# Routed slots: whole slots first, left-over rows last in four 128-row slots

**Profiler page.** One profiled execution on the slowest core, in us unless ns is written; L12 is line 12 of the kernel. 1 busy time (PEld: TensorE's weight loads), 2 busy tenths in 40 slices (PEclk: granted clock), 3 DMA queues, 4 the chain that ended last, 5 costly groups with the idle time before them and its releaser, 6 DMA issues.

```text
span 309.3 us, 7379 instructions
## 1 busy us (share of the span) xinstructions
PE 294.7 (95%) x2164; PEld 258.4 (84%) x2165; DVE 206.2 (67%) x768; ACT 176.9 (57%) x331; POOL 159.4 (52%) x184
## 2 busy tenths in 40 slices
PE   1999989999999999999999999999999999999996
PEld 1566767778779776888889999999999999988885
DVE  4656789776757768495854666666666666546876
ACT  2697478747855364733234777777777777433230
POOL 6200306657646575747640177777777777760000
PEclk9999999999999999999999999999999999999999
DMA  7922125101111110101332233333333331008972
GB/s 195 334 74 73 35 70 172 55 9 52 38 43 33 39 45 26 63 19 54 114 119 55 54 103 103 99 100 104 113 89 93 102 98 61 29 3 229 293 226 69
DMA packets 32086, 28.48 MB, mean 92 GB/s; under 512 B 3991, under 2 KB 28704, under 8 KB 32064
## 3 DMA queue, kind: packets, MB, share of 16 engines
q1 hardware_dynamic: 27520, 19.73, 23.1%
q0 software_dynamic: 4544, 8.47, 8.2%
HBM read 15.63 MB, written 13.47 MB: 94 GB/s over the span
## 4 chain that ended last, share of the span: by engine, by line
PE 87%; DVE 6%; ACT 3%; DMA 2%; POOL 1%; issue 1%; SPq 0%; DVEq 0%
PE ps L1128 11%; PE ps L915 11%; PE ps L917 11%; PE ps L916 11%; PE ps L1064 9%; PE ps L979 9%; PE ps L952 7%; PE ps L966 5%; PE ps L1107 3%; PE ps L1000 3%; PE ps L934 2%; ACT prob L427 2%; PE ps L938 2%; DMA smalls<-small 2%; DVE nmax L608 1%; PE ps L930 1%
## 5 line engine op out<-in xcount | busy, mean ns | idle before, releaser
L390 POOL DMA_INDIRECT ybuf<-yrow,yid x78 | 77.1, 989 | 41.3 <-DVE yrow L844 21.3
L369 POOL DMA_INDIRECT xbuf<-xrow,pos x64 | 63.4, 990 | 21.0 <-issue 18.0
L834 DVE TENSOR_TENSOR ehid<-esil,ps 128x512 f32<-128x512 f32 x39 | 26.8, 687 | 33.8 <-ACT esil L536 33.7
L915 PE MATMUL ps<-gT_hi,w_slot 128*128 128x256 f32 x156 | 47.2, 303 | 0.1
L501 ACT ACTIVATE sil<-ps 128x512 f32<-128x512 f32 x32 | 19.1, 598 | 47.0 <-PE ps L917 46.9
L917 PE MATMUL ps<-gT_hi,w_slot 128*128 128x256 f32 x156 | 43.9, 282 | 0.0
L916 PE MATMUL ps<-gT_lo,w_slot 128*128 128x256 f32 x156 | 43.9, 281 | 0.0
L1128 PE MATMUL ps<-w_dn,ehid 128*128 x312 | 41.3, 275 | 0.2 <-issue 0.2
L547 ACT ACTIVATE w_slot<-w_parts 128x1024 fp32r x39 | 41.0, 1052 | 0.4 <-issue 0.4
L536 ACT ACTIVATE esil<-ps 128x512 f32<-128x512 f32 x39 | 23.3, 597 | 28.5 <-PE ps L917 27.2
L1128 PEld LDWEIGHTS ps<-w_dn,ehid 128*128 128x128 f32 x312 | 38.3, 192 | 0.5 <-issue 0.4
(11 more groups left out here) (140 smaller groups left out, 574.0 us busy)
## 6 DMA issues: line engine op xcount, KB each, us to landing
xg<-xbuf SPq DMA_DIRECT2D x39, 130.0 KB
raw<-wall SPq DMA_DIRECT2D x10, 256.0 KB, 2.8
xrow<-ybuf SPq DMA_DIRECT2D x8, 256.0 KB, 5.4
xbuf<-padrow SPq DMA_DIRECT2D x15, 130.0 KB, 2.9
out<-x_all SPq DMA_DIRECT2D x7, 256.0 KB, 4.2
x_all<-x SPq DMA_DIRECT2D x3, 512.0 KB, 7.2
w_dn<-wall SPq DMA_DIRECT2D x1, 1280.0 KB, 8.3
ybuf<-yrow,yid POOLq DMA_INDIRECT x78, 2.3
```

The lines of the kernel that those rows point to most:

```text
L369: pl.indirect_dma_start(out=xbuf, out_offset=bass.IndirectOffsetOnAxis(ap=pos[:, g, n:n + 1], axis=0), in_=xrow[k][b % 2][:, tile, :], in_ ...
L390: pl.indirect_dma_start(out=ybuf, out_offset=bass.IndirectOffsetOnAxis(ap=yid[q][:, k:k + 1], axis=0), in_=yrow[q][:, k, :], in_offset=Non ...
L915: pe.matmul(dst, a_lo, b_hi, start=True, stop=False)
```

**Timings so far.**

| what | value |
|---|---|
| time, median of 3 runs | 311.74 us (311.44 to 312.01) |
| profiled execution | 311.09 us, span 309.3 us |
| TensorE matmul (PE) busy | 294.7 us, 95% of the span |
| VectorE (DVE) busy | 206.2 us, 67% |
| ScalarE (ACT) busy | 176.9 us, 57% |
| GpSimd (POOL) busy | 159.4 us, 52% |
| chain that ended last | PE 87%, DVE 6%, ACT 3%, DMA 2%, POOL 1% |
| clock granted to TensorE | full speed in all 40 slices |

**Reference program.**

```python
def _L0_ffn_ref(x, router_w, expert_bias, w1, w3, w2, sw1, sw3, sw2):
    E, NSH, TOPK = (8, 2, 2)
    def _ffn(x, w1, w2, w3):
        return jax.nn.silu(x @ w1.T) * (x @ w3.T) @ w2.T
    xf = x.reshape(-1, d)                     # 4096 tokens of 128
    shared = sum of _ffn over the NSH shared experts
    logits = xf @ router_w.T + expert_bias
    rw, sel = jax.lax.top_k(logits, TOPK)
    rw = jax.nn.softmax(rw, axis=-1)
    ...
    out = sum over the E experts of combine[:, e] * _ffn(xf, w1[e], w2[e], w3[e])
    return out + shared
x = x + attention(layernorm(x))               # causal, 4 sequences of 1024, C = 128
x = x + _L0_ffn_ref(layernorm(x), ...)        # hidden size 256
```

**Patch.** The 39 slots are taken in another order. Each expert's count is cut into whole slots of 256 rows and a left-over. The whole slots of all experts come first, then the left-overs, one slot per expert, sorted by their size, the largest first. In the last four slots only the first 128 rows are loaded, transposed, multiplied and scattered: with eight left-overs in falling order, an assertion states that those there have at most 128 rows. The loop has eight turns in place of nine, and seven slots stand after it. The tables of starts and experts take more small VectorE instructions and are worked out in four parts instead of three, in other places between the gate products of the shared experts.

```diff
+    HALVES = 4
-    TURNS = -(-SLOTS // 4)
+    TURNS = (SLOTS - HALVES) // 4
+    for s in range(SLOTS - HALVES, SLOTS):
+        assert all(KTOP * NTOK - R * (s - k + 1) <= k * R // 2 for k in range(1, E + 1))
...
+        def tiles_of(i, off):
+            return 1 if off >= SLOTS - HALVES else 2
+        def blocks(a, n):
+            return a.rearrange("p (m r) -> p m r", m=2)[:, :, 0:n * P]
...
-                sp.dma_start(xg[q][:], slot_dram(bass.ds(r, R))).then_inc(s_xg[q], 16)
+                sp.dma_start(xg[q % 4][:, 0:n, :], slot_dram(bass.ds(r, n * P), n)).then_inc(s_xg[q % 4], 16)
...
-                for k in range(2):
+                for k in range(tiles_of(i, off)):
                     pl.indirect_dma_start(out=ybuf, ...
...
-                act.activation(esil[par][:], bank(slot_banks(par)[0]), ACT.Silu).then_inc(S["esilu"], 1)
+                act.activation(blocks(esil[par][:], n), blocks(bank(slot_banks(par)[0]), n), ACT.Silu).then_inc(S["esilu"], 1)
...
+            def left_order():
+                own.link(ve.scalar_tensor_tensor(out=left[:], in0=left[:], scalar=float(E), in1=iota_e[0:1, :], op0=ALU.mult, op1=ALU.add))
+                own.link(ve.max(big[:], left[:]))
...             (four more instructions on 1x8)
+            def left_rows():
+                own.link(ve.tensor_tensor(t64[:], iota8(E), big[:].unsqueeze(2).broadcast_to([1, E, E]), ALU.is_equal))
...             (seven more on 1x8 to 1x64)
+                own.link(ve.tensor_tensor(past[:, :, E:2 * E], iota8(SLOTS), slot_k[:].unsqueeze(2).broadcast_to([1, SLOTS, E]),
+                                          ALU.is_equal))
...
             for g in range(2, NB):
                 mul(g, 0)
                 if g == 2:
-                    slot_rows()
+                    left_order()
                 mul(g, 1)
+                if g == 2:
+                    left_rows()
+                if g == 3:
+                    step_table()
                 add_shared(g - 1)
                 if g + 1 < NB:
                     x2_rest(g + 1)
                 mul(g, 2)
                 if g == 2:
-                    step_table()
+                    slot_rows()
                 mul(g, 3)
...
             def x_transpose(i, off):
-                for t in range(2):
+                for t in range(tiles_of(i, off)):
...             def e_up(i, off):
                 for m in range(4):
-                    last = product(bank(slot_banks(par)[m // 2], R, m % 2 * R), w_slot[par][:, m, 0, :], w_slot[par][:, m, 1, :],
-                                   gT_hi[par][:], gT_lo[par][:])
+                    n = tiles_of(i, off) * P
+                    last = product(bank(slot_banks(par)[m // 2], n, m % 2 * R), w_slot[par][:, m, 0, :], w_slot[par][:, m, 1, :],
+                                   gT_hi[par][:, 0:n], gT_lo[par][:, 0:n])
...             def e_down(i, off, ex):
-                for t in range(2):
+                for t in range(tiles_of(i, off)):
```

More of the change, by code:

```diff
@@ L67, in build @@
     SCALE = float(C) ** -0.5
-    assert C == P and HID == 2 * P and E == 8 and SLOTS % 4 == 3 and TB == 8 and NSH == 2
+    assert C == P and HID == 2 * P and E == 8 and SLOTS % 4 == 3 and HALVES == 4 and TB == 8 and NSH == 2
     assert wall.shape[2] == WCOLS
+    for s in range(SLOTS - HALVES, SLOTS):
+        assert all(KTOP * NTOK - R * (s - k + 1) <= k * R // 2 for k in range(1, E + 1))
     x_rows = x.rearrange("b (t p) c -> p (b t) c", p=P)
@@ L143, in build @@
         padpos = sb("padpos", [1, E], I32)
-        t8 = [sb(f"t8_{n}", [1, E]) for n in range(3)]
+        t8 = [sb(f"t8_{n}", [1, E]) for n in range(7)]
         t8i = sb("t8i", [1, E], I32)
@@ L148, in build @@
         iota_s = sb("iota_s", [1, SLOTS])
-        past = sb("past", [1, SLOTS, E])
-        past2 = sb("past2", [1, SLOTS, E])
+        past = sb("past", [1, SLOTS, 2 * E])
+        past2 = sb("past2", [1, SLOTS, 2 * E])
+        slot_k = sb("slot_k", [1, SLOTS])
+        row_w = sb("row_w", [1, 2 * E])
+        name_w = sb("name_w", [1, 2 * E])
         slot_e = sb("slot_e", [1, SLOTS])
         slot_t = sb("slot_t", [1, SLOTS])
-        slot_w = sb("slot_w", [1, 4 * TURNS + 4])
-        step_w = sb("step_w", [1, TURNS])
-        step_wi = sb("step_wi", [1, TURNS], I32)
+        slot_w = sb("slot_w", [1, 4 * TURNS + 8])
+        step_w = sb("step_w", [1, TURNS + 1])
+        step_wi = sb("step_wi", [1, TURNS + 1], I32)
         slot_ri = sb("slot_ri", [1, SLOTS], I32)
@@ L214, in slot_banks, with slot_dram @@
             return (4, 5) if par == 0 else (2, 3)
-        def slot_dram(r):
-            return xbuf[r, :].rearrange("(p t) c -> p t c", t=2)
+        def slot_dram(r, tiles=2):
+            return xbuf[r, :].rearrange("(p t) c -> p t c", t=tiles)
+        def tiles_of(i, off):
+            return 1 if off >= SLOTS - HALVES else 2
+        def blocks(a, n):
+            return a.rearrange("p (m r) -> p m r", m=2)[:, :, 0:n * P]
         def rstd_of(b):
@@ L279, in _ @@
             for n in range(SPARE):
-                r = E * REGION + n * R
+                r = E * REGION + (E + n) * R
                 sp.dma_start(slot_dram(slice(r, r + R)), padrow[:]).then_inc(s_pad0, 16)
@@ L288, in _ @@
             sp.wait_ge(S["tabr"], 1)
-            END = E * REGION + (SPARE - 1) * R
+            END = E * REGION + (E + SPARE - 1) * R
             first = [sp.value_load(slot_ri[0:1, q:q + 1], min_val=0, max_val=END) for q in range(4)]
@@ L301, in load_slot @@
                 sp.wait_ge(S["emeta"], done(p - 4))
+                n = tiles_of(i, q)
                 r = sp.value_load(slot_ri[0:1, bass.ds(p, 1)], min_val=0, max_val=END)
-                sp.dma_start(xg[q][:], slot_dram(bass.ds(r, R))).then_inc(s_xg[q], 16)
-            with sp.Fori(1, TURNS - 1) as i:
+                sp.dma_start(xg[q % 4][:, 0:n, :], slot_dram(bass.ds(r, n * P), n)).then_inc(s_xg[q % 4], 16)
+            with sp.Fori(1, TURNS) as i:
                 for q in range(4):
                     load_slot(i, q)
-            for q in range(3):
-                load_slot(TURNS - 1, q)
+            for p in range(4 * TURNS, SLOTS):
+                load_slot(0, p)
             sp.wait_ge(S["yall"], 1)
@@ L382, in _, with send_y @@
             send(NG - 1)
-            def send_y(i, q):
-                p = 4 * i + q
+            def send_y(i, off):
+                p, q = 4 * i + off, off % 4
                 pl.wait_ge(S["yid"], done(p))
@@ L392, in send_y @@
                                           oob_is_err=False).then_inc(s_yw[q], 16)
-            with pl.Fori(0, TURNS - 1) as i:
+            with pl.Fori(0, TURNS) as i:
                 for q in range(4):
                     send_y(i, q)
-            for q in range(3):
-                send_y(TURNS - 1, q)
+            for p in range(4 * TURNS, SLOTS):
+                send_y(0, p)
             for q in range(4):
-                pl.wait_ge(s_yw[q], 2 * 16 * (TURNS if q < 3 else TURNS - 1))
+                pl.wait_ge(s_yw[q], 16 * sum(tiles_of(0, p) for p in range(q, SLOTS, 4)))
             pl.nop().then_inc(S["yall"], 1)
@@ L529, in x_out @@
                 act.wait_ge(S["eh"], done(p - 2))
-                act.activation(gT_hi[par][:], bank(0, R), ACT.Copy).then_inc(S["xhi"], 1)
+                n = tiles_of(i, off) * P
+                act.activation(gT_hi[par][:, 0:n], bank(0, n), ACT.Copy).then_inc(S["xhi"], 1)
             def e_silu(i, off):
@@ L535, in e_silu @@
                 act.wait_ge(S["emul"], done(p - 2))
-                act.activation(esil[par][:], bank(slot_banks(par)[0]), ACT.Silu).then_inc(S["esilu"], 1)
+                n = tiles_of(i, off)
+                act.activation(blocks(esil[par][:], n), blocks(bank(slot_banks(par)[0]), n), ACT.Silu).then_inc(S["esilu"], 1)
             def turn_word(i):
@@ L543, in w_copy @@
                 p, par = 4 * i + off, off % 2
-                ex = bass.ds(act.snap((word >> (3 * off)) & 7), 1)
+                place = off if off < 4 * TURNS else off - 4 * TURNS
+                ex = bass.ds(act.snap((word >> (3 * place)) & 7), 1)
                 act.wait_ge(S["eh"], done(p - 2))
@@ L557, in _ @@
             w_copy(0, 2, word)
-            with act.Fori(0, TURNS - 1) as i:
+            with act.Fori(0, TURNS) as i:
                 word = turn_word(i)
@@ L563, in _ @@
                     w_copy(i, off + 3, word)
-            x_out(0, LAST)
-            e_silu(0, LAST - 1)
+            word = turn_word(TURNS)
+            for p in range(4 * TURNS, LAST - 1):
+                x_out(0, p + 2)
+                e_silu(0, p + 1)
+                if p + 3 <= LAST:
+                    w_copy(0, p + 3, word)
             e_silu(0, LAST)
@@ L744, in add_shared, with iota8, along @@
                 ve.tensor_tensor(xc, xc, bank(down_bank(g, 0)).rearrange("p (t c) -> p t c", c=C), ALU.add).then_inc(S["addb"], 1)
+            rows, whole, ends, left, big, base, turn = t8
+            def iota8(n):
```

(96 more changed lines are left out.)

**Outcome.** Change in run time: -0.83%.

The kernel takes 309.29 us after the change (median of 4 runs, 308.88 to 309.80) against 311.88 us before in the same comparison: 2.6 us less, a ratio of 0.9917 with a 95% interval of 0.9899 to 0.9936.

The account below looks back on a forecast made before the run. TensorE was taken to bound the slots: 0.62 us saved in each of the last four, 2.5 us, against 0.2 us of waiting, so 311.74 - 2.5 + 0.2 = 309.4 us, range 307.3 to 312.6.

Parts of the forecast that it names:

- TensorE bounds the slots, and what it saves goes into the end nearly in full.: Last four slots, ahead of the shared experts' second half: TensorE has no idle time, 2.54 us a slot; 2.5 us saved.
- Transposes and down product halve, 0.52 us a slot.: Each of the last four slots: transposes save 0.07 us of 0.14 us, the down product 0.45 us of 0.89 us.
- The weight loads set the pace of the narrow up product, so halving its columns saves about 0.1 us a slot.: Last four slots: twelve up matmuls keep twelve loads, at least 0.11 us apart against 0.12 us now; about 0.1 us saved.
- The rival, two passes for an fp32r matmul of 128 columns and 314.6 us.: Narrow up product grows from 1.51 to about 2.7 us, 0.7 us more a slot; slower by over 0.2% got 0.22.
- 0.2 us of waiting on TensorE for the later gate products.: Shared experts ahead of the slots: the third group's gate products come later, with 0.2 us allowed for TensorE waiting.
- 3.5 us of table work that were forecast: VectorE, between gate products with up to 1.37 us of slack: some 3.5 us more of small table instructions.
- The sum.: Whole kernel: 311.74 us less 2.5 us for four slots plus 0.2 us of waiting gives 309.4 us.

**Why the prediction was right.**

The main cause of the measured outcome: the last four slots take TensorE, the engine that bounds this part, 2.6 us less, and that comes off the end in full. A slot is a block of 256 rows of one expert; the up product multiplies it with w1 and w3, the down product with w2, and the last four slots now have 128 rows. With the new order and tables kept but those slots at full width, the kernel took 312.27 us, ratio to before 1.001 (0.9997 to 1.0023), and the stretch of the last slots took TensorE the same 14.57 us as before; with them narrow it takes 12.09 us and the kernel 309.29 us. Of the 2.59 us, 2.48 us are in that stretch and 0.11 us in a transpose just ahead of it.

- **"TensorE bounds the slots, and what it saves goes into the end nearly in full."** Right. TensorE was busy in the whole stretch before and after, at the full granted clock, and the part behind it takes 38.4 us in both.
- **"Transposes and down product halve, 0.52 us a slot."** Right, and slightly low for the transposes. With the down product computed for both halves again the four slots took 1.79 us more, 0.45 us a slot, as forecast, and the kernel 311.56 us, so it carries most of the gain; the median grew by 2.3 us, 0.5 us more than the trace explains, with 1.8 us between the fastest and the slowest of its ten runs. The transposes gave 0.11 us and not 0.07 us. The down product has eight records and eight weight loads for its four plain f32 matmuls in a slot of full width (312 of each in 39 slots, 296 after), and halving the rows takes away whole matmuls with their loads.
- **"The weight loads set the pace of the narrow up product, so halving its columns saves about 0.1 us a slot."** The size was right: with 256 columns put back in the four slots the stretch grew by 0.39 us, 0.10 us a slot, and the kernel took 309.77 us. (Between its own starts the up product fell from 1.51 to 1.37 us, but 0.05 us of that came back in the down product behind it: 0.50 us behind a narrow up product, 0.45 us behind one of 256 columns.) That columns do not set the pace is shown: with 64 columns the stretch stayed at 12.09 us and the kernel took 309.42 us, the matmuls still starting 0.11 us apart. That it is the load is the likely reading and not shown by itself: load and matmul records go 0.11 us apart together, and bf16 matmuls, also with a 128x128 load each, start 0.03 us apart, but no four-byte matmul here goes without a load of its own. The Trainium skill's page "TensorE: Matmul & The Clock Gate", section "LDWEIGHTS (loading the stationary operand)", gives a load in nanoseconds as columns over 1.2, from which follows an estimate of 107 ns for 128 columns; the spacing in the trace agrees, with 0.11 us from load to load, while the record of one load lasts 0.19 us. The same page of the Trainium skill, section "Back-to-back issue gap", gives about 81 ns for one matmul in a stream with 128 columns; the narrow fp32r matmuls here took 111 ns, and the measurement decides.
- **The rival, two passes for an fp32r matmul of 128 columns and 314.6 us.** (fp32r is the four-byte type in which the high and low parts of the up product are kept.) It fell: each narrow matmul has one record and one weight load, and they start 0.11 us apart.
- **"0.2 us of waiting on TensorE for the later gate products."** (A gate product is VectorE's multiplication in a shared expert, whose result TensorE waits for.) This term was too large: the measured wait is none. VectorE was busy 3.9 us longer than before in the kernel that has the new tables and full width (210.1 against 206.2 us), close to the 3.5 us of table work that were forecast, and its idle time ahead of one gate product shrank from 1.37 to 0.16 us. But TensorE still started each product without a gap: three delayed gate products were ready 0.77, 0.69 and 0.49 us ahead, and both kernels take 20.95 us from the last rank matmuls to the first slot.
- **The sum.** 2.5 us saved less 0.2 us, 309.4 us, was forecast from 311.74 us, a gain of 2.3 us; measured were 2.6 us (311.88 to 309.29 us). By the trace the four slots explain 2.59 us of it, and the interval of the ratio reaches from 2.0 to 3.1 us. That the two times differ by only 0.1 us is in part luck: the gain was forecast 0.3 us too small, and the kernel before came out 0.14 us slower in this comparison than the time that was started from.

**What to carry to other kernels.**

Before halving the rows of a block, count which of its matmuls disappear and which only get narrower: here 0.45 us a slot was saved where four f32 matmuls became two and their loads went with them, and 0.10 us where twelve of them kept theirs and lost half their columns. An up product like this one gains little more from still fewer rows; whether it would gain from fewer weight loads was not tried. Work on another engine is free only up to its slack, and that slack is counted in the time to the instruction that waits: here VectorE's idle time was nearly used up, and its results still came at least 0.49 us before TensorE wanted them. And where a median is compared with a forecast, compare the gains and not the times: the starting value moves too.

**What the runs showed of the hardware.**

An fp32r matmul with a fresh 128x128 weight load starts every 0.23 us with 512 columns, every 0.12 us with 256, and every 0.11 us with 128 and with 64: from 128 columns down the price is flat here. Plain f32 matmuls of only 8 columns, with a load for each record, are no faster: eight records take 0.92 us (87.30 to 88.22 us in the kernel after). In bf16, 8 columns and a load take 0.03 us. The first matmul of an up product behind a down product and a transpose is followed later than the others: by 0.14 us with 128 columns and by 0.20 us with 256.

Executions of the same code up to slot 34 (but for one transpose) reached it between 256.04 and 257.71 us in five profiles. Part of it is there early: the first score matmul started at 11.18 us in the earliest of the five and at 12.73 us in the latest. A comparison of single spans is therefore blind to effects under some 2 us, and the length of a stretch inside the trace is the better measure: from the last rank matmuls to the first slot it was 20.95 us in each of six profiles, those of the kernels before and after and of the four variants.
